# A recurrence in which VectorE's loop is cut one stage later and one update swaps its two waits

## Chip, core and metric

One core of a Trainium2 chip. The metric is the device time of one execution in microseconds (us), as the median of several runs.

## What is computed

The kernel runs four residual layers on `x` (16 batches, 128 time steps, 256 features) with a condition vector `cond`:

```python
x = x + attention_0(x, cond)      # masked attention, 16 heads
x = x + gru(cond, x)              # scan over the 128 steps, 256 features
x = x + rk4(cond, cond, x)        # scan over the 128 steps, 256 features
x = x + attention_3(x, cond)      # 16 batches, 16 heads
```

The change touches the third line. Each of its 128 steps is a Runge-Kutta step of order four, so the derivative is evaluated four times, each time at a state that the one before has made:

```python
def _derivative(q, p, drive, coupling, bias):
    i_couple = jnp.tanh(q) @ coupling.T
    dq = q - q ** 3 / 3.0 - p + drive + i_couple + bias
    dp = EPSILON * (q + ALPHA - BETA * p)
    return (dq, dp)
# _rk4_step: dq1..dq4 at q, q + DT/2*dq1, q + DT/2*dq2, q + DT*dq3
q_next = q + DT / 6.0 * (dq1 + 2 * dq2 + 2 * dq3 + dq4)
```

The GRU of line two feeds the drive of line three, so step t of the Runge-Kutta scan and step t + 2 of the GRU run side by side.

## The kernel before

The features lie on the partitions (two groups of 128) and the 16 batches beside them, so nearly every tile of the recurrence is 128 x 32. Each engine has its own instruction list, written out by hand; between engines, and between dependent instructions of one engine, stand waits on semaphores. There is no scheduler: the order in the code is the order of execution.

One step has four stages, 0 to 3. In each stage TensorE multiplies `tanh(q)` by the coupling matrix. The hyperbolic tangent is split into a high part, `tanh_hi`, which ScalarE makes (line 817), and a low part, `tanh_lo`, which VectorE makes by a subtraction (`tanh_low`, line 1213); `coupling_high` (line 540) and `coupling_low` (line 547) are the two sets of products. ScalarE also makes `tanh_full` (line 818) and `q_squared` (line 819). Meanwhile VectorE makes the part of the next state that needs no products: `cubic_term` (line 1217) and `make_stage_base` (line 1221), whose result is `stage_base`. When both the products (`coupling_ready`) and the base (`stage_base_ready`) are there, `update_q` (line 1224) adds them, once into PSUM for ScalarE (printed in a profile as `bank<-bank,stage_base`) and once into SBUF (`q_state<-bank,stage_base`). The first of the two releases ScalarE's next `tanh_hi`, and so the next stage.

Between these, VectorE carries the linear sums of the later stages (`start_linear`, `add_linear`, printed as `bank<-p_state,drive_scaled`, `bank<-q_clipped,bank` and `bank<-q_state,bank`), the second variable (`p_next`, `p_state`, fed by GpSimd's `p_sum`), and the GRU's elementwise work (`h_low`, `times_reset`, `candidate_input`, `keep_part`, `lose_part`, `new_h`). TensorE has the GRU's products behind the products of stages 0 to 2.

Each helper's wait is a call ahead of an instruction. Where an instruction has two, the builder lets the instruction itself carry the one that is written first and puts the other on a semaphore instruction of its own just ahead of it, which VectorE's queue works off by itself. A wait value that depends on the loop counter needs a register, and so register instructions; several in a row become one fused register instruction (FUSED_REGOPS in a profile, ISA in a listing).

VectorE's list is `first_part` (line 1236) and `last_part` (line 1268) in turn. `first_part(t)` holds stages 0 and 1 of step t, `last_part(t)` stages 2 and 3. Five steps are written out, then a hardware loop of 30 passes (line 1325) holds four steps, each as `last_part(t)` and `first_part(t + 1)`, and the end is written out again. So 29 times VectorE's queue jumps back from behind stage 1 of one step to stage 2 of the same step. The loops of the other engines are separate from this one.

Of the kernel before, what the change touches and what calls it, by code (L numbers as in the profile page):

```python
# [67 lines left out]
def cond_resid_kernel(nc, x_cbn, x_seq, cond_rows, cond_t, wq_t, wk_t, wv_t, b0, w_ih, w_hh, b_ih, b_hh, b_hn,  # L68
                      coupling_t, bias_t, w_emb, b_emb, g_norm, w_qkv, g_q, g_k, w_out, identity_in, identity16_in, row_consts_in, stack_in, select_in, out):
    ctx = ExitStack()  # L70
    with ctx:
# [3 lines left out]
        def sem(name):  # L75
            return ctx.enter_context(nc.semaphore(name))
# [122 lines left out]
        stage_base_ready = sem("stage_base_ready")  # L199
        b_hn_rows_ready = sem("b_hn_rows_ready")  # L200
        coupling_ready = sem("coupling_ready")
# [155 lines left out]
        def coupling_sum(s):  # L357
            return bank[s % 2][:, 0:32]
# [7 lines left out]
        def q_psum(s):  # L366
            return bank[4 + s % 2][:, 0:32]
        tanh_full = bank[6][:, 0:64].rearrange("p (s n) -> p s n", s=2)

        with nc.Block() as block:  # L370
# [730 lines left out]
            def _(dve):  # L1101
# [84 lines left out]
                def times_reset(tau):  # L1186
                    dve.wait_ge(cand_products_ready, tau + 1)
                    stt(reset_times, reset_tanh[:], 1.0, cand_psum, ALU.add, ALU.mult).then_inc(reset_times_ready, 1)

                def candidate_input(tau, p):  # L1190
                    dve.wait_ge(reset_times_ready, tau + 1)
                    stt(cand_in[:], reset_times, 0.5, cand_row[:, p]).then_inc(cand_in_ready, 1)
                h_flat = h_tile[:].rearrange("p k b -> p (k b)")

                def keep_part(tau):
                    dve.wait_ge(update_gate_ready, tau + 1)
                    V.tensor_tensor(kept_part[:], update_gate[:], h_flat, ALU.mult)

                def lose_part(ready):
                    stt(lost_part, update_gate[:], -1.0, cand_tile[:], ALU.add, ALU.mult).then_inc(ready, 1)  # L1200
# [12 lines left out]
                def tanh_low(t, s):  # L1213
                    dve.wait_ge(tanh_full_ready, t * 4 + s + 1)
                    V.tensor_tensor(tanh_lo[:, s % 2], tanh_full[:, s % 2], tanh_hi[:, s % 2], ALU.subtract).then_inc(tanh_lo_ready, 1)  # L1215

                def cubic_term(t, s):
                    dve.wait_ge(q_squared_ready, t * 4 + s + 1)
                    stt(cubic[:, s % 2], q_squared[:, s % 2], -3 * stage_rows[s][s + 1] / a[s], q_psum(s), ALU.add, ALU.mult).then_inc(cubic_ready, 1)

                def make_stage_base(t, s):
                    stt(stage_base[:, s % 2], cubic[:, s % 2], -a[s] / 3, linear[:, s]).then_inc(stage_base_ready, 1)

                def update_q(t, s):
                    dve.wait_ge(coupling_ready, t * 4 + s + 1)
                    dve.wait_ge(stage_base_ready, t * 4 + s + 1)
                    stt(q_psum(s + 1), coupling_sum(s), a[s], stage_base[:, s % 2]).then_inc(q_psum_ready, 1)
                    stt(q_state[:, (s + 1) % 4], coupling_sum(s), a[s], stage_base[:, s % 2]).then_inc(q_state_ready, 1)

# [3 lines left out]
                def add_linear(j, i, value):  # L1233
                    return stt(linear[:, j], value, stage_rows[j][i + 1], linear[:, j])

                def first_part(t, p, g, has_new_h=True):
# [15 lines left out]
                    make_stage_base(t, 0)  # L1252
                    start_linear(1)
                    update_q(t, 0)

                    start_linear(2)
# [7 lines left out]
                    add_linear(2, 0, q_clipped[:, p])  # L1264
                    add_linear(3, 0, q_clipped[:, p])
                    update_q(t, 1)

                def last_part(t, p, g, prep):

                    dve.wait_ge(q_state_ready, t * 4 + 3)  # L1270
                    add_linear(2, 1, q_state[:, 1])
                    add_linear(3, 1, q_state[:, 1])
                    tanh_low(t, 2)
                    cubic_term(t, 2)
                    if g:
                        times_reset(t + 2)
                    dve.wait_ge(cubic_ready, t * 4 + 3)
                    make_stage_base(t, 2)
                    if g:
                        candidate_input(t + 2, p)  # L1280
                    add_linear(3, 2, q_state[:, 2])
                    update_q(t, 2)

                    if prep:
                        dve.wait_ge(p_sum_ready, t + 1)
                        dve.wait_ge(q_state_ready, t * 4 + 4)
                        stt(p_next[:], q_state[:, 3], p_row[4], p_sum[:]).then_inc(p_next_ready, 1)
                    tanh_low(t, 3)
                    cubic_term(t, 3)
                    if prep:  # L1290
                        dve.wait_ge(p_next_ready, t + 1)
                        V.tensor_scalar(p_state[:], p_next[:], CLAMP - P_SHIFT, -CLAMP - P_SHIFT, ALU.min, ALU.max).then_inc(p_state_ready, 1)
                    dve.wait_ge(cubic_ready, t * 4 + 4)
                    make_stage_base(t, 3)
                    if g:
                        keep_part(t + 2)
                        lose_part(lost_part_ready)
                    update_q(t, 3)
# [23 lines left out]
                for t in range(5):  # L1322
                    last_part(t, t % 2, True, True)
                    first_part(t + 1, (t + 1) % 2, True)
                with nc.Fori(0, (T - 8) // 4, engines=(mybir.EngineType.DVE,)) as u:
                    for i in range(4):
                        last_part(u * 4 + (5 + i), (5 + i) % 2, True, True)
                        first_part(u * 4 + (6 + i), i % 2, True)
                last_part(T - 3, 1, True, True)
                first_part(T - 2, 0, False)  # L1330
                last_part(T - 2, 0, False, True)
# [167 lines left out]
```

## Time and profile before

| | before |
|---|---|
| median of 3 runs | 1272.27 us (1268.02 to 1272.41) |
| the profiled execution, its own time | 1274.74 us |
| its span, first to last instruction | 1273.0 us |
| attention of layer 0 and the GRU's input products | 0 to about 374 us |
| the recurrence, 128 steps | about 374 to 1001 us |
| norm and attention of layer 3 | about 1001 to 1273 us |

In the profile VectorE is called DVE, ScalarE ACT, TensorE PE (its weight loads PEld), GpSimd POOL. Work of the engine's queue alone (register, branch and semaphore instructions) is marked DVEq and not counted as busy. A row of a timeline gives the start and the duration, which overlap: VectorE starts an instruction about 0.10 us after the one before it, while each lasts about 0.19 us until its result is written.

### The profile page before, as it was taken

Reading aid. Unit: us, or ns where it says so; the run is one execution under the profiler, and the core shown is the slowest. Engines: PE = TensorE matmul, PEld = TensorE weight load, DVE = VectorE, ACT = ScalarE, POOL = GpSimd, SP = SyncE. Lnnn points to the kernel's source line nnn. Section 1 sums busy time; section 2 is a strip of 40 time slices with the busy share of each in tenths; the row PEclk is TensorE's granted clock in tenths of the full one; section 3 lists DMA queues with packets and bytes.
Section 4 is the critical chain, followed back from the end, with each engine's and each line's share of the span. In section 5 each row is a group of like instructions: output and inputs, shape, how many; then the busy total and the mean of one; then the engine's idle time right before and its main releaser. Section 6 shows DMA issues by size and latency. Waiting matters only on the chain.

```text
span 1273.0 us, 58404 instructions
## 1 busy us (share of the span) xinstructions
PE 1058.7 (83%) x20209; PEld 803.1 (63%) x20209; DVE 1009.0 (79%) x5919; ACT 779.9 (61%) x4134; POOL 454.2 (36%) x1232
## 2 busy tenths in 40 slices
PE   2998888887988888888888888888888779888887
PEld 1444444443457777777777777777777656666766
DVE  0768888785359999999999999999999447777674
ACT  1568788786246666666666666666666337776664
POOL 2446665653412323232323232323222134433440
PEclk9999999999875555555555555555555568888886
DMA  8000000000000000000000000000000000000000
GB/s 316 17 2 2 2 2 2 2 2 1 1 2 2 0 0 0 0 0 0 0 0 0 0 0 0 0 0 0 0 0 0 1 1 6 13 8 8 11 10 14
DMA packets 10854, 13.48 MB, mean 11 GB/s; under 512 B 6036, under 2 KB 8728, under 8 KB 10648
## 3 DMA queue, kind: packets, MB, share of 16 engines
q1 hardware_dynamic: 10792, 12.67, 2.9%
q8 instruction: 37, 0.61, 0.2%
q14 instruction: 25, 0.20, 0.1%
HBM read 10.57 MB, written 2.10 MB: 10 GB/s over the span
## 4 chain that ended last, share of the span: by engine, by line
DVE 43%; PE 33%; ACT 12%; issue 9%; POOL 1%; DMA 1%; SPq 1%; DVEq 0%; ACTq 0%; POOLq 0%
DVE bank L1184 16%; DVE stage_base L1184 6%; PE bank L460 6%; DVE tanh_lo L1215 5%; DVE cubic L1184 4%; PE bank L638 4%; PE bank L527 3%; DVE q_state L1184 3%; PE bank L439 3%; ACT bank L818 3%; PE bank L668 3%; DVE negmax L1128 3%; ACT tanh_hi L817 2%; ACT probs_t L753 2%; PE bank L661 2%
## 5 line engine op out<-in xcount | busy, mean ns | idle before, releaser
L544 PE MATMUL bank<-tanh_hi,coupling_parts 128*128 128x16 f16 x6144 | 250.4, 176 | 100.2 <-ACT tanh_hi L817 81.2
L544 PEld LDWEIGHTS bank<-tanh_hi,coupling_parts 128*128 128x128 bf16 x6144 | 203.9, 105 | 142.2 <-ACT tanh_hi L817 118.7
L817 ACT ACTIVATE tanh_hi<-bank 128x32 f16<-128x32 f32 x512 | 100.9, 197 | 246.1 <-DVE bank L1184 246.1
L1128 DVE TENSOR_REDUCE negmax<-bank 128x2 f32<-128x512 f32 x256 | 170.5, 688 | 66.2 <-PE bank L439 65.2
L558 PE MATMUL bank<-h_split,w_hh_parts 128*128 128x16 f16 x4608 | 205.6, 175 | 2.4 <-DVE h_split L1211 2.3
L558 PEld LDWEIGHTS bank<-h_split,w_hh_parts 128*128 128x128 bf16 x4608 | 177.6, 105 | 4.2 <-DVE h_split L1211 2.7
L1053 POOL TENSOR_TENSOR p_pairs<-p_terms 128x32 f32<-128x32 f32 x127 | 31.8, 251 | 399.9 <-ACT p_terms L829 399.9
L753 ACT ACTIVATE probs_t<-bank 128x512 f32<-128x512 f32 x256 | 149.0, 601 | 20.0 <-PE bank L444 19.1
L560 PE MATMUL bank<-h_split,w_hh 128*128 128x16 f16 x1536 | 154.1, 174 | 0.0
L1084 POOL TENSOR_TENSOR qk_rstd<-qk_mean,minus_half 128x32 f32<-128x32 f32 x16 | 86.8, 5427 | 127.5 <-DVE qk_mean L1349 127.5
L550 PE MATMUL bank<-tanh_lo,coupling 128*128 128x16 f16 x2048 | 130.7, 174 | 0.6
L819 ACT ACTIVATE q_squared<-bank 128x32 f32<-128x32 f32 x512 | 116.9, 228 | 0.0
L1215 DVE TENSOR_TENSOR tanh_lo<-bank,tanh_hi 128x32 f16<-128x32 f32 x512 | 97.8, 191 | 4.9 <-ACT bank L818 0.3
L560 PEld LDWEIGHTS bank<-h_split,w_hh 128*128 128x128 f16 x1536 | 100.4, 104 | 0.0
L1184 DVE SCALAR_TENSOR_TENSOR bank<-bank,stage_base 128x32 f32<-128x32 f32 x512 | 99.5, 194 | 0.2
L1184 DVE SCALAR_TENSOR_TENSOR stage_base<-cubic,bank 128x32 f32<-128x32 f32 x512 | 95.7, 187 | 4.6
L818 ACT ACTIVATE bank<-bank 128x32 f32<-128x32 f32 x512 | 98.7, 193 | 0.0
L1184 DVE SCALAR_TENSOR_TENSOR bank<-p_state,drive_scaled 128x32 f32<-128x32 f32 x512 | 98.3, 192 | 0.0
L444 PE MATMUL bank<-q_max_rows,k_rows 32*128 32x256 f16 x512 | 97.0, 288 | 1.1 <-ACT probs_t L753 1.1
L550 PEld LDWEIGHTS bank<-tanh_lo,coupling 128*128 128x128 f16 x2048 | 94.2, 104 | 3.4 <-DVE tanh_lo L1215 0.3
L439 PE MATMUL bank<-k_rows,qk_rows 32*128 32x256 f16 x512 | 92.6, 292 | 3.3 <-DVE negmax L1128 2.8
L1184 DVE SCALAR_TENSOR_TENSOR q_state<-bank,stage_base 128x32 f32<-128x32 f32 x512 | 92.0, 180 | 0.2 <-issue 0.2
(168 smaller groups left out, 2800.6 us busy)
## 6 DMA issues: line engine op xcount, KB each, us to landing
mask_rows<-in_cond_rows_dram SPq DMA_DIRECT2D x4, 512.0 KB, 7.5
SEQ<-in_x_seq_dram SPq DMA_DIRECT2D x1, 2048.0 KB, 14.9
out_dram<-v_batch SPq DMA_DIRECT2D x16, 128.0 KB, 1.7
cand_all<-in_x_cbn_dram SPq DMA_DIRECT2D x3, 512.0 KB, 7.6
w_hh_sb<-in_w_hh_dram SPq DMA_DIRECT2D x1, 768.0 KB
w_ih_sb<-in_w_ih_dram SPq DMA_DIRECT2D x1, 768.0 KB
w_qkv_sb<-in_w_qkv_dram SPq DMA_DIRECT2D x1, 768.0 KB
cand_all<-in_x_cbn_dram SPq DMA_DIRECT2D x2, 256.0 KB, 4.0
```

Source lines behind the costliest of these rows:

```text
L439: return mm(bank[i % 3][:, qc * N:(qc + 1) * N], qk_rows[rows, u % 4, 0, qc * 128:(qc + 1) * 128], k_rows[rows, u % 6], start=(qc == 0), s ...
L544: mm(bank[s % 2][:, m * B:(m + 1) * B], coupling_parts[:, part, k, m * 128:(m + 1) * 128], tanh_hi[:, s % 2, k * B:(k + 1) * B], start=(pa ...
L550: i = mm(bank[s % 2][:, m * B:(m + 1) * B], coupling_16[:, k, m * 128:(m + 1) * 128], tanh_lo[:, s % 2, k * B:(k + 1) * B], start=False, s ...
L558: mm(dst, w_hh_parts[:, part, k, columns], h_split[:, k, 0], start=(first and k == 0 and part == 0), stop=False, skip_group_check=True)
L560: i = mm(dst, w_hh_16[:, k, columns], h_split[:, k, 1], start=False, stop=(k == KC - 1), skip_group_check=True)
L753: nc.scalar.activation(probs0_t[:, i % 8].rearrange("p c q -> p (c q)"), bank[3 + i % 2][:], ACT.Exp).then_inc(probs0_t_ready, 1)
L817: activation(tanh_hi[:, s % 2], q_psum(s), ACT.Tanh).then_inc(tanh_hi_ready, 1)
L818: activation(tanh_full[:, s % 2], q_psum(s), ACT.Tanh).then_inc(tanh_full_ready, 1)
L819: activation(q_squared[:, s % 2], q_psum(s), ACT.Square).then_inc(q_squared_ready, 1)
L1128: nc.vector.tensor_reduce(negmax0[:, u % 2, :, j], bank[i % 3][:].rearrange("p (c k) -> p c k", c=KC), AXIS_X, ALU.max, negate=True).then_ ...
L1184: stt = lambda o, i0, sc, i1, op0=ALU.mult, op1=ALU.add: V.scalar_tensor_tensor(out=o, in0=i0, scalar=sc, in1=i1, op0=op0, op1=op1)
L1215: V.tensor_tensor(tanh_lo[:, s % 2], tanh_full[:, s % 2], tanh_hi[:, s % 2], ALU.subtract).then_inc(tanh_lo_ready, 1)
```

## The change

It has two parts. First, `update_q` asks for its two waits in the other order when the stage is 0. Second, the code of stage 2 is moved from the start of `last_part` to the end of `first_part`. The calls stay as they are, so the work comes in the same sequence, but the loop's body now begins with stage 3 and ends with stage 2.

```diff
                 def update_q(t, s):
-                    dve.wait_ge(coupling_ready, t * 4 + s + 1)
-                    dve.wait_ge(stage_base_ready, t * 4 + s + 1)
+                    if s == 0:
+                        dve.wait_ge(stage_base_ready, t * 4 + s + 1)
+                        dve.wait_ge(coupling_ready, t * 4 + s + 1)
+                    else:
+                        dve.wait_ge(coupling_ready, t * 4 + s + 1)
+                        dve.wait_ge(stage_base_ready, t * 4 + s + 1)
...
                     update_q(t, 1)
 
-                def last_part(t, p, g, prep):
-
                     dve.wait_ge(q_state_ready, t * 4 + 3)
                     add_linear(2, 1, q_state[:, 1])
...
                     update_q(t, 2)
+
+                def last_part(t, p, g, prep):
 
                     if prep:
                         dve.wait_ge(p_sum_ready, t + 1)
```

On VectorE, the update of stage 0 inside the loop, before. In brackets stand the semaphores that an instruction waits for, in the queue's order: the first on the semaphore instruction ahead of it, the last carried by the instruction.

```order
L1211 TENSOR_TENSOR h_split<-h_tile,h_split 128x2x16 [waits h_hi_ready]
L1184 SCALAR_TENSOR_TENSOR stage_base<-cubic,bank 128x32 [waits linear0_ready]
L1184 SCALAR_TENSOR_TENSOR bank<-p_state,drive_scaled 128x32
L1184 SCALAR_TENSOR_TENSOR bank<-bank,stage_base 128x32 [waits stage_base_ready,coupling_ready]
L1184 SCALAR_TENSOR_TENSOR q_state<-bank,stage_base 128x32
```

The same place on VectorE in the changed kernel:

```order
L1211 TENSOR_TENSOR h_split<-h_tile,h_split 128x2x16 [waits h_hi_ready]
L1184 SCALAR_TENSOR_TENSOR stage_base<-cubic,bank 128x32 [waits linear0_ready]
L1184 SCALAR_TENSOR_TENSOR bank<-p_state,drive_scaled 128x32
L1184 SCALAR_TENSOR_TENSOR bank<-bank,stage_base 128x32 [waits coupling_ready,stage_base_ready]
L1184 SCALAR_TENSOR_TENSOR q_state<-bank,stage_base 128x32
```

Nothing moved here but the two waits: the semaphore instruction now asks for the products, and the update carries the wait for its base.

On VectorE, the entry of the loop before, to which the queue also jumps back (from stage 1's update, the two rows ahead of the branch; the fused instruction makes five register values):

```order
L1184 SCALAR_TENSOR_TENSOR bank<-bank,stage_base 128x32 [waits stage_base_ready,coupling_ready]
L1184 SCALAR_TENSOR_TENSOR q_state<-bank,stage_base 128x32
L1325 UNCONDITIONAL_BRANCH
L1325 ISA
L1184 SCALAR_TENSOR_TENSOR bank<-q_state,bank 128x32 [waits q_state_ready]
L1184 SCALAR_TENSOR_TENSOR bank<-q_state,bank 128x32
L1215 TENSOR_TENSOR tanh_lo<-bank,tanh_hi 128x32 [waits tanh_full_ready]
```

The entry of the loop in the changed kernel, behind stage 2's update; there are two fused instructions of three values each, and the second waits for GpSimd's sum:

```order
L1184 SCALAR_TENSOR_TENSOR bank<-bank,stage_base 128x32 [waits stage_base_ready,coupling_ready]
L1184 SCALAR_TENSOR_TENSOR q_state<-bank,stage_base 128x32
L1329 UNCONDITIONAL_BRANCH
L1329 ISA
L1290 ISA [waits p_sum_ready]
L1184 SCALAR_TENSOR_TENSOR p_next<-q_state,p_sum 128x32 [waits q_state_ready]
L1215 TENSOR_TENSOR tanh_lo<-bank,tanh_hi 128x32 [waits tanh_full_ready]
```

The jump moved from in front of two linear sums and a low part to in front of `p_next` and a low part. The lists of TensorE, ScalarE, GpSimd's recurrence and SyncE are as before.

## Rows read from the trace of the kernel before

**Rows 1.** Windows view, the recurrence: start:end, length, busy time by engine, granted clock.

```profile
374.00:1001.00 627.00, 526.59 (x14986) 475.92 (x14982) 600.56 (x5102) 380.98 (x3176) 175.66 (x764) 0.50 0.00 0
```

**Rows 2.** Waits view, the recurrence: who waited for whom, total, times, longest.

```profile
ACT tanh_hi L817 <- DVE bank L1184: 246.1, 511, 0.9
...
DVE bank L1184 <- DVE q_state L1184: 7.6, 29, 0.3
```

**Rows 3.** Timeline, VectorE, stage 0 of step 69: start, duration, engine, line, operation.

```profile
711.63 0.19 DVE L1184 SCALAR_TENSOR_TENSOR bank<-q_clipped,bank 128x32 f32<-128x32 f32 x1
...
711.85 0.19 DVE L1184 SCALAR_TENSOR_TENSOR stage_base<-cubic,bank 128x32 f32<-128x32 f32 x1
711.96 0.19 DVE L1184 SCALAR_TENSOR_TENSOR bank<-p_state,drive_scaled 128x32 f32<-128x32 f32 x1
712.14 0.20 DVE L1184 SCALAR_TENSOR_TENSOR bank<-bank,stage_base 128x32 f32<-128x32 f32 x1
```

**Rows 4.** Timeline, VectorE, base and update of stage 0 in steps 0 and 127.

```profile
373.97 0.19 DVE L1184 SCALAR_TENSOR_TENSOR stage_base<-cubic,bank 128x32 f32<-128x32 f32 x1
...
374.26 0.20 DVE L1184 SCALAR_TENSOR_TENSOR bank<-bank,stage_base 128x32 f32<-128x32 f32 x1
...
996.13 0.19 DVE L1184 SCALAR_TENSOR_TENSOR stage_base<-cubic,bank 128x32 f32<-128x32 f32 x1
...
996.42 0.20 DVE L1184 SCALAR_TENSOR_TENSOR bank<-bank,stage_base 128x32 f32<-128x32 f32 x1
```

**Rows 5.** Timelines, TensorE and ScalarE, stages 0 and 1 of step 69.

```profile
711.68 0.25 PE L550 MATMUL bank<-tanh_lo,coupling 128*128 128x16 f16 x4
...
712.18 0.20 PE L560 MATMUL bank<-h_split,w_hh 128*128 128x16 f16 x2
712.23 0.31 PE L558 MATMUL bank<-h_split,w_hh_parts 128*128 128x16 f16 x6
712.39 0.20 PE L560 MATMUL bank<-h_split,w_hh 128*128 128x16 f16 x2
712.63 0.22 PE L544 MATMUL bank<-tanh_hi,coupling_parts 128*128 128x16 f16 x2
...
712.38 0.20 ACT L817 ACTIVATE tanh_hi<-bank 128x32 f16<-128x32 f32 x1 [0.56 <-DVE bank L1184]
```

**Rows 6.** Timeline, VectorE, stages 1 to 3 across a jump back; then without one.

```profile
713.33 0.19 DVE L1184 SCALAR_TENSOR_TENSOR bank<-bank,stage_base 128x32 f32<-128x32 f32 x1
...
713.87 0.29 DVE L1184 SCALAR_TENSOR_TENSOR bank<-q_state,bank 128x32 f32<-128x32 f32 x2 [0.26 <-DVE q_state L1184]
714.07 0.18 DVE L1215 TENSOR_TENSOR tanh_lo<-bank,tanh_hi 128x32 f16<-128x32 f32 x1
...
714.69 0.19 DVE L1184 SCALAR_TENSOR_TENSOR bank<-bank,stage_base 128x32 f32<-128x32 f32 x1
...
715.01 0.19 DVE L1184 SCALAR_TENSOR_TENSOR p_next<-q_state,p_sum 128x32 f32<-128x32 f32 x1
715.24 0.19 DVE L1215 TENSOR_TENSOR tanh_lo<-bank,tanh_hi 128x32 f16<-128x32 f32 x1
...
715.90 0.19 DVE L1184 SCALAR_TENSOR_TENSOR bank<-bank,stage_base 128x32 f32<-128x32 f32 x1
...
718.37 0.19 DVE L1184 SCALAR_TENSOR_TENSOR bank<-bank,stage_base 128x32 f32<-128x32 f32 x1
...
718.91 0.19 DVE L1215 TENSOR_TENSOR tanh_lo<-bank,tanh_hi 128x32 f16<-128x32 f32 x1
...
719.56 0.19 DVE L1184 SCALAR_TENSOR_TENSOR bank<-bank,stage_base 128x32 f32<-128x32 f32 x1
```

**Rows 7.** Source view, VectorE's fused register instructions: count, ns least/median/most, first and last start.

```profile
L1325 DVEq FUSED_REGOPS  x30: 85/85/98, 400.0 to 968.5; - x30
...
L1240 DVEq FUSED_REGOPS  x120: 46/46/53, 402.4 to 985.3; - x120
```

**Rows 8.** DMA view from 402 to 988 us, by queue: packets, MB, share.

```profile
q14 instruction: 2, 0.02, 0.0%
```

## The prediction

> **What bounds the kernel now.** The change lies in the recurrence, so the windows view comes first: it takes 627 of the 1273 us, and VectorE is busy in 600.56 of them [rows 1]. The engines are a ring, though, and a busy share says little in a ring. What counts is who waits for whom, and that is the waits view: ScalarE's `tanh_hi` waits 511 times for VectorE's update, 246.1 us in all [rows 2]. With 128 steps of four stages that is nearly every stage. So whatever makes an update start earlier starts the next stage earlier, and a microsecond on VectorE's way to an update is a microsecond of the run. The third view is the timeline of VectorE around the two places that the change touches. In it I look at the distance from the end of what an instruction waits for to its start.
>
> **The swapped waits.** In stage 0 of step 69 the base starts at 711.85 and ends at 712.04; the update starts at 712.14, so 0.10 us behind the end of its base [rows 3]. The instruction in between started at 711.96, and VectorE takes a new instruction about every 0.10 us, so it could have taken the update from 712.06. The products were there first: the last four matmuls end at 711.68 + 0.25 = 711.93, 0.11 us ahead of the base [rows 5]. So the base is what ends the wait, and it is asked for by the semaphore instruction that stands alone ahead of the update.
>
> What does a carried wait cost in the same place? The base itself has one, for the linear sum, with one instruction in between as well: that sum starts at 711.63 and ends at 711.82, and the base starts at 711.85, 0.03 us later [rows 3]. The semaphore instruction ahead of the update will then wait for the products, which came 0.11 us ahead of the base. It passes while the base is still being written, and the update starts 0.03 instead of 0.10 us behind the base: 0.07 us earlier. The rows are rounded to 0.01, so 0.06 to 0.08.
>
> Steps 0 and 127 show the same 0.29 us from the start of the base to that of the update as step 69 does, 374.26 - 373.97 and 996.42 - 996.13 [rows 4]; the pattern stands in all 128 steps, inside the loop and outside. The term is 128 x 0.07 = 9.0 us less, between 7.7 and 10.2.
>
> It counts only if the next wait does not take it. The next links are ScalarE and TensorE. ScalarE sat idle for 0.56 us before its `tanh_hi` at 712.38 [rows 5], so it can start 0.07 earlier. TensorE's next coupling products start at 712.63, 0.05 us behind the end of `tanh_hi` (712.58). Ahead of them stand the GRU's products, whose last pair starts at 712.39 [rows 5]. An earlier such pair starts at 712.18 and the matmuls behind it at 712.23, so a pair holds the engine's entry for 0.05 us and TensorE is free at 712.44, 0.19 us before it is needed [rows 5]. The cover is wider than the gain. Everything behind the update on VectorE in stage 1 depends on it or follows it in order, so the step as a whole gets shorter by the 0.07.
>
> **The moved jump.** The queue jumps back 29 times, and each time the first linear sum of stage 2 finds VectorE idle, 7.6 us in all, 0.26 each [rows 2, 6]. From stage 1's update at 713.33 to stage 2's at 714.69 it takes 1.36 us; without a jump it takes 719.56 - 718.37 = 1.19 us [rows 6]. So a jump costs 0.17 us there, 29 x 0.17 = 4.9 us. The low part is 0.20 us late (0.74 us behind the update instead of 0.54) and 0.03 of that is regained by the next update, since the instructions behind it close up [rows 6].
>
> After the change the jump stands behind stage 2's update; call its start U. Without a jump `p_next` starts at U + 0.32 (715.01) and the low part at U + 0.55 (715.24) [rows 6]. Between them lies slack: the two are 0.23 apart and need only 0.10. With the jump the first instruction of the body started 0.54 us behind the update (713.87) [rows 6]. That included a fused register instruction of five values, 85 ns; one of two values takes 46 ns [rows 7], so 13 ns for a value more, and one of three about 59 ns, an estimate from these two rows. The new entry has two of three, 118 ns for 85, and a gap of some 0.03 us between them: 0.06 later. So `p_next` starts at about U + 0.60 and the low part at U + 0.70, 0.15 us late. With the same 0.03 regained, 0.12 us remain where there were 0.17: 29 x 0.05 = 1.5 us less.
>
> The bounds: if the second register instruction costs nothing, the low part is 0.09 late, 0.06 remain, and 29 x 0.11 = 3.2 us are saved. If it costs twice the 0.06 and nothing is regained, the low part is 0.21 late and 29 x 0.04 = 1.2 us are lost. I take 1.5, as it stands on the durations of [rows 7]. The wait for GpSimd's sum, now on the second register instruction, is no new one: `p_next` at 715.01 has waited for it before, and that is earlier than U + 0.54.
>
> **Sum.** 9.0 + 1.5 = 10.5 us less. Against the profiled execution, 1274.74 us, that is 1264.2; the median of the runs lies 2.5 us below that execution, so 1272.27 - 10.5 = **1261.8 us**. The terms' bounds give 6.5 to 13.4 us less, 1258.9 to 1265.8.
>
> **Rivals.** *No difference between a wait that stands alone and one that is carried, or the gain is swallowed on the way.* Then only the jump counts and the time is 1272.27 - 1.5 = 1270.8. For it speaks that the last GRU matmuls, read by their ends, hold TensorE until 712.59, which would leave 0.04 instead of 0.19 us of cover [rows 5]; against it, that TensorE starts matmuls long before the ones ahead have ended, and that the 0.10 and 0.03 us stand side by side in one stage. 7 in 100. The Trainium skill ("VectorE: DVE Perf Modes", section "The DRAIN you can't avoid") has a rule on this side: a row of copies takes the same with a semaphore behind each as with one behind the last, so "the semaphore costs nothing extra". By that rule the sum would be 1.5 us alone. The trace does not agree for a wait: the update starts 0.08 us after VectorE could have taken it [rows 3].
>
> *The products come last.* The swap loses as soon as the products of stage 0 arrive after the base: the semaphore instruction then waits for them and the 0.07 us come on top. In the worst case all 128 do: 9.0 us more, 1.5 less, 1279.8 us. The products are 0.11 us ahead [rows 5], and nothing ahead of them is delayed by the change; the low part that starts them is the same. 3 in 100.
>
> *The jump is dearer in its new place*, for instance because the queue has to fetch the body's first instructions anew. Taking the idle 0.26 us a second time, 29 x 0.26 = 7.5 us come back, and the time is 1269.3. Against it: between 402 and 988 us, in which all jumps lie, only two packets of instructions were moved [rows 8], and the body starts only some ten instructions later. 5 in 100. The Trainium skill ("Runtime: NRT & Kernel Launch", section "Instruction fetch mechanics") says that a taken branch whose target is outside the two blocks that the engine holds forces a fetch by DMA before work goes on. By that rule this rival comes true if the new entry and the jump fall into different blocks; the trace of before shows no such fetch.
>
> **Numbers.** The forecast has 85 in 100. A measurement of this kernel can tell about 0.5% from no change, 6.4 us, so faster means below 1265.9: 0.85 for faster. Within 0.5% lie the first and the third rival, 0.12; slower is the second, 0.03. The range takes the bounds of the terms, 1258.9 to 1265.8, and widens them for the scatter of three runs, which reached 4.3 us below their median and hardly above it: 1256.5 to 1266.5.
>
> **What will show it.** In the profile after, the update of stage 0 should start 0.03 us behind the end of its base and 0.22 behind its start, where it was 0.29. The step without a jump should be 0.07 us shorter, with stages 1 to 3 as long as before. The row of 29 idle times should name `p_next`, and stage 2's update to stage 3's should take about 1.33 us across a jump, with stage 1's to stage 2's back at 1.19. The prediction is wrong if the update moves but `tanh_hi` on ScalarE or the products on TensorE do not, if the products end the wait in stage 0, or if the distance across a jump grows beyond 1.42 us.

## The result, and the profile after

The changed kernel takes 1262.49 us (median of 22 runs, 1252.81 to 1279.27), the kernel before 1272.61 us in 22 runs beside it: a ratio of 0.992, with a 95% interval of 0.9894 to 0.9946. That is 10.1 us less. The forecast was 10.5 us less and 1261.8 us. Three runs of the changed kernel and two of the one before lie over 1.5% above the fastest of their kernel, and the ratio, here and below, is of the other runs.

The profiled executions of the two kernels differ by more, 1274.74 to 1255.59 us. The rest of that difference lies outside the recurrence, in parts that the change doesn't touch: the first update of the recurrence starts anywhere between 366 and 375 us in the profiles of the ten kernels here. Why was not followed. So the profiles are compared over one stretch, from the first update of the recurrence to the last. The view of one tile gives its ends. A row there is line, engine, operation and count, then least, median and greatest duration in ns, then the first and the last start in us. Before:

```profile
L1184 DVE SCALAR_TENSOR_TENSOR bank<-bank,stage_base x512: 189/193/200, 374.3 to 1000.0; 128x32 f32<-128x32 f32 x171
```

After:

```profile
L1184 DVE SCALAR_TENSOR_TENSOR bank<-bank,stage_base x512: 189/193/200, 366.1 to 981.9; 128x32 f32<-128x32 f32 x171
```

625.7 us have become 615.8: 9.9 us less. The starts of these 512 updates also show in which stage the time went. Summed over the 128 steps (127 for the last column), the time from one stage's update to the next is, in us:

| | 0 to 1 | 1 to 2 | 2 to 3 | 3 to 0 | all |
|---|---|---|---|---|---|
| before | 152.16 | 157.35 | 153.46 | 162.73 | 625.70 |
| after | 151.95 | 152.15 | 157.86 | 153.81 | 615.78 |

The last column is where the swapped waits act: 8.9 us less. The jump left the second column and came back in the third: 5.2 less, 4.4 more, 0.8 us gained.

**The swapped waits.** Timeline of VectorE in stage 0 of step 69, after, to be laid beside [rows 3]:

```profile
698.42 0.19 DVE L1184 SCALAR_TENSOR_TENSOR stage_base<-cubic,bank 128x32 f32<-128x32 f32 x1
698.52 0.19 DVE L1184 SCALAR_TENSOR_TENSOR bank<-p_state,drive_scaled 128x32 f32<-128x32 f32 x1
698.64 0.20 DVE L1184 SCALAR_TENSOR_TENSOR bank<-bank,stage_base 128x32 f32<-128x32 f32 x1
```

The base ends at 698.61 and the update starts at 698.64, 0.03 us later, where it was 0.10. Step 69 is no exception: by the unrounded starts in the traces, all 128 updates of stage 0 start 0.033 to 0.035 us behind the end of their base, where it was 0.103 to 0.105. The products end at least 0.09 us ahead of the base in all 128, before and after.

The traces also show what the 0.10 us are made of. The source view of the semaphore instruction ahead of an update, before (count, least, median and greatest ns, first and last start):

```profile
L1226 DVEq EVENT_SEMAPHORE  x512: 21/21/21, 374.2 to 999.9; - x171
```

In stage 0 of before it starts 39 ns behind the end of the base, takes 21, and the update starts 45 ns behind its end (medians of 128). After, it waits for the products and starts 60 ns ahead of the end of the base, so none of the three is left on the way. TensorE and ScalarE at the same place, beside [rows 5]:

```profile
698.25 0.25 PE L550 MATMUL bank<-tanh_lo,coupling 128*128 128x16 f16 x4
...
698.95 0.20 PE L560 MATMUL bank<-h_split,w_hh 128*128 128x16 f16 x2
699.12 0.49 PE L544 MATMUL bank<-tanh_hi,coupling_parts 128*128 128x16 f16 x12
```

```profile
698.87 0.20 ACT L817 ACTIVATE tanh_hi<-bank 128x32 f16<-128x32 f32 x1 [0.49 <-DVE bank L1184]
```

The products end at 698.50, still 0.11 us ahead of the base. `tanh_hi` waits 0.49 us instead of 0.56, and the next coupling products start 0.05 us behind its end (699.07), as before. The last GRU pair starts 0.17 us ahead of them, where it was 0.24. The gain of 0.07 has come out of the idle time on ScalarE and TensorE, and both still have some left.

**The moved jump.** Timeline of VectorE from stage 2's update to stage 3's, after, across a jump back:

```profile
701.01 0.19 DVE L1184 SCALAR_TENSOR_TENSOR bank<-bank,stage_base 128x32 f32<-128x32 f32 x1
...
701.63 0.19 DVE L1184 SCALAR_TENSOR_TENSOR p_next<-q_state,p_sum 128x32 f32<-128x32 f32 x1 [0.34 <-DVE q_state L1184]
701.74 0.18 DVE L1215 TENSOR_TENSOR tanh_lo<-bank,tanh_hi 128x32 f16<-128x32 f32 x1
...
702.36 0.19 DVE L1184 SCALAR_TENSOR_TENSOR bank<-bank,stage_base 128x32 f32<-128x32 f32 x1
```

`p_next` starts 0.62 us behind the update, the low part 0.73, and the next update 1.35, against 1.21 without a jump [rows 6]. The source view of the two fused register instructions (count, least, median and greatest ns, first and last start):

```profile
L1329 DVEq FUSED_REGOPS  x30: 62/63/63, 392.7 to 952.1; - x30
```

```profile
L1290 DVEq FUSED_REGOPS  x30: 64/64/65, 392.8 to 952.2; - x30
```

The waits of the recurrence, after, beside [rows 2]:

```profile
ACT tanh_hi L817 <- DVE bank L1184: 232.8, 511, 0.8
...
DVE p_next L1184 <- DVE q_state L1184: 10.0, 29, 0.4
```

ScalarE waits 13.3 us less for the update. The 29 idle times behind the jump now stand ahead of `p_next` and have grown from 7.6 to 10.0 us, though the run is shorter: the idle time is longer and lies where more of it is covered.

### The profile page after: what moved, and what is told of

The parts are those of the page before. It is cut to its first block, busy times and chain, and to the rows that moved or that the text cites. A ratio compares the mean times of both kernels' runs of the same rounds, so it can differ in the third digit from the quotient of the medians.

```text
span 1253.8 us, 58404 instructions
## 1 busy us (share of the span) xinstructions
PE 1040.3 (83%) x20209; PEld 794.3 (63%) x20209; DVE 999.2 (80%) x5919; ACT 782.5 (62%) x4134; POOL 454.3 (36%) x1232
## 4 chain that ended last, share of the span: by engine, by line
DVE 44%; PE 32%; ACT 12%; issue 9%; POOL 1%; DMA 1%; SPq 1%; DVEq 0%; ACTq 0%; POOLq 0%
DVE bank L1184 16%; PE bank L460 6%; DVE stage_base L1184 6%; DVE tanh_lo L1215 4%; DVE cubic L1184 4%; DVE q_state L1184 4%; PE bank L638 4%; PE bank L527 3%; DVE negmax L1128 3%; PE bank L668 3%; PE bank L439 3%; ACT bank L818 3%; ACT probs_t L753 2%; ACT tanh_hi L817 2%; PE bank L661 2%
```

## The experiments

Diffs are against the changed kernel. What decides is the stretch from the first to the last update, since whole times scatter by more than most of the effects.

### One part at a time

With the swap alone, the loop is cut where it was:

```diff
                     add_linear(3, 0, q_clipped[:, p])
                     update_q(t, 1)
 
+                def last_part(t, p, g, prep):
+
                     dve.wait_ge(q_state_ready, t * 4 + 3)
...
                     update_q(t, 2)
 
-                def last_part(t, p, g, prep):
-
                     if prep:
```

> Only the waits of stage 0's update are swapped; the loop is cut where it was. The theory (a wait that ends last costs 0.07 us more when it stands alone ahead of an instruction than when the instruction carries it) expects the update of stage 0 to start 0.03 us behind the end of its base in all 128 steps, and the stretch from the first to the last update of the recurrence, 625.7 us before, to fall by 9.0 to 616.7, with the 29 jumps still at 1.36 us from stage 1's update to stage 2's. The whole time falls by 9.0 to about 1263.5. The rival (the moved jump gave the gain, the swap nothing) expects 625.7 and no change.

With the move alone, the waits are those of before:

```diff
                 def update_q(t, s):
-                    if s == 0:
-                        dve.wait_ge(stage_base_ready, t * 4 + s + 1)
-                        dve.wait_ge(coupling_ready, t * 4 + s + 1)
-                    else:
-                        dve.wait_ge(coupling_ready, t * 4 + s + 1)
-                        dve.wait_ge(stage_base_ready, t * 4 + s + 1)
+                    dve.wait_ge(coupling_ready, t * 4 + s + 1)
+                    dve.wait_ge(stage_base_ready, t * 4 + s + 1)
```

> Only stage 2 is moved; the waits stand as before. The changed kernel's trace says that the jump costs 0.15 us in its new place against 0.17 plus 0.01 before, so the theory expects 0.8 us less in the recurrence, 624.9 us from first to last update, which cannot be told from no change by the whole time. My prediction on record had 1.5 us. The rival (the move gave the gain) expects about 616 us.

The view of the tile, swap alone:

```profile
L1184 DVE SCALAR_TENSOR_TENSOR bank<-bank,stage_base x512: 189/193/200, 374.6 to 991.6; 128x32 f32<-128x32 f32 x171
```

Move alone:

```profile
L1184 DVE SCALAR_TENSOR_TENSOR bank<-bank,stage_base x512: 190/193/200, 369.3 to 994.5; 128x32 f32<-128x32 f32 x171
```

The swap alone gives 617.0 us, 8.7 less than before, and the move alone 625.1 (from the unrounded starts), 0.6 less. Unrounded, 8.65 and 0.56 add up to 9.2, and the whole change gave 9.9, so the parts add up to within 0.7 us. Stage by stage the swap alone takes 8.8 us out of "3 to 0" (153.93) and leaves the rest; the move alone leaves that column as before (162.83) and moves the jump's 5 us from the second column to the third. The timelines show the same distances, the base to the update of stage 0 with the swap alone:

```profile
707.56 0.19 DVE L1184 SCALAR_TENSOR_TENSOR stage_base<-cubic,bank 128x32 f32<-128x32 f32 x1
...
707.78 0.20 DVE L1184 SCALAR_TENSOR_TENSOR bank<-bank,stage_base 128x32 f32<-128x32 f32 x1
```

With the move alone:

```profile
706.59 0.19 DVE L1184 SCALAR_TENSOR_TENSOR stage_base<-cubic,bank 128x32 f32<-128x32 f32 x1
...
706.88 0.20 DVE L1184 SCALAR_TENSOR_TENSOR bank<-bank,stage_base 128x32 f32<-128x32 f32 x1
```

0.22 and 0.29 us: the order of the two waits sets it, wherever the loop is cut. Whole times: the move alone 1272.83 us, a ratio of 0.9977 (0.9929 to 1.0025), no difference that can be told. The swap alone took 1256.30, 1264.84, 1278.69 and 1279.03 us in its four runs, too few and too far apart to tell by themselves; its stretch is what counts.

### The products made late, without and with the swap

To turn the order of arrival round, the low part of stage 0 is put behind the base's inputs, so the products come last. Once with the waits of before (the diff of the move alone, and this), once with the swap (this alone):

```diff
                     start_linear(0).then_inc(start0_ready, 1)
-                    tanh_low(t, 0)
                     dve.wait_ge(q_squared_ready, t * 4 + 1)
...
                         h_low(t + 1)
+                    tanh_low(t, 0)
                     dve.wait_ge(linear0_ready, t + 1)
```

> The changed kernel with the old order of the waits, and the low part of stage 0 moved from the third place of the stage to right ahead of the base, so that the products end after the base: the standalone wait is then for the base, the carried one for the products. From the rows: the low part starts 0.4 us later, its products end 0.25 us behind the base, and the update follows the products by about 0.03 us, some 0.25 us later than before, 128 times: about 32 us slower than before, near 1304 us.

> The same late low part, with the swapped waits: the standalone wait is for the products, which now end last. The theory expects the swap to lose here what it gained there: the update 0.07 us later than in the kernel with the old order of waits, 128 x 0.07 = 9.0 us slower than that one, near 1313 us. The rival (the swap is better whatever comes last, or a carried wait for an engine's own result is the cheap one) expects no difference or a gain between the two.

Both are slower, since the products are late; what counts is the difference of the two. Late products with the waits of before, VectorE and TensorE:

```profile
720.09 0.18 DVE L1184 SCALAR_TENSOR_TENSOR stage_base<-cubic,bank 128x32 f32<-128x32 f32 x1
...
720.54 0.20 DVE L1184 SCALAR_TENSOR_TENSOR bank<-bank,stage_base 128x32 f32<-128x32 f32 x1 [0.16 <-PE bank L550]
```

```profile
720.23 0.27 PE L550 MATMUL bank<-tanh_lo,coupling 128*128 128x16 f16 x4 [0.24 <-DVE tanh_lo L1215]
```

Late products with the swap:

```profile
719.96 0.18 DVE L1184 SCALAR_TENSOR_TENSOR stage_base<-cubic,bank 128x32 f32<-128x32 f32 x1
...
720.48 0.20 DVE L1184 SCALAR_TENSOR_TENSOR bank<-bank,stage_base 128x32 f32<-128x32 f32 x1 [0.24 <-PE bank L550]
```

```profile
720.10 0.28 PE L550 MATMUL bank<-tanh_lo,coupling 128*128 128x16 f16 x4 [0.24 <-DVE tanh_lo L1215]
```

The products end at 720.50 and 720.38, and the update starts 0.04 us behind them without the swap, 0.10 with it. By the unrounded starts it is 0.037 to 0.039 and 0.107 to 0.108 us in all 128 steps. The stretch is 655.9 us without and 664.3 with, so the swap costs 8.4 us here; in "3 to 0" it is 193.06 against 201.98, 8.9 more. Whole times agree: 1306.46 and 1316.16 us, ratios of 1.0253 (1.0172 to 1.0334) and 1.0335 (1.026 to 1.041). So a wait that stands alone costs the 0.07 us for both things waited for here, VectorE's own base and TensorE's products, provided that it is the last to be met; whether the swap gains or loses depends on which of the two comes last.

### The swap in all stages

```diff
                 def update_q(t, s):
-                    if s == 0:
-                        dve.wait_ge(stage_base_ready, t * 4 + s + 1)
-                        dve.wait_ge(coupling_ready, t * 4 + s + 1)
-                    else:
-                        dve.wait_ge(coupling_ready, t * 4 + s + 1)
-                        dve.wait_ge(stage_base_ready, t * 4 + s + 1)
+                    dve.wait_ge(stage_base_ready, t * 4 + s + 1)
+                    dve.wait_ge(coupling_ready, t * 4 + s + 1)
```

> The changed kernel with the waits swapped in all four stages. In stages 1 to 3 of the changed kernel the products arrive 0.09 to 0.11 us ahead of the update and the base some 0.10 to 0.12 ahead, and the update starts as soon as VectorE takes its next instruction, so neither order ends the wait: the theory expects 0 to 0.02 us more in each of the 384 updates, 615.8 to 623 us from the first update of the recurrence to the last, against 615.8 in the changed kernel. The rival (a standalone wait for the base costs 0.07 us everywhere) expects 384 x 0.07 = 27 us less, 589 us.

```profile
L1184 DVE SCALAR_TENSOR_TENSOR bank<-bank,stage_base x512: 191/199/200, 370.9 to 988.4; 128x32 f32<-128x32 f32 x171
```

617.6 us from the unrounded starts, 1.8 more than the changed kernel (the single run took 1264.65 us). In stages 1 to 3 two instructions stand between the base and its update, so when VectorE comes to the update its base is there already (in stage 1 it starts 0.11 us behind the end of its base in either order), and there is no wait to make cheaper. This part of the change is worth something in stage 0 alone, where one instruction stands between.

### The jump behind stage 0

```diff
                     start_linear(1)
                     update_q(t, 0)
 
+                def last_part(t, p, g, prep):
+
                     start_linear(2)
...
                     update_q(t, 2)
 
-                def last_part(t, p, g, prep):
-
                     if prep:
```

> The changed kernel with the loop's body cut behind stage 0, so that three linear sums stand between the jump and the low part of stage 1. The theory (a jump costs what it delays the low part: the first instruction 0.54 us behind the update, plus 0.10 for each instruction ahead of the low part, less the 0.55 at which the low part starts without a jump, less 0.03 regained) expects 0.54 + 0.30 - 0.55 - 0.03 = 0.26 us for each jump, 29 times, against 0.15 in the changed kernel: 3.2 us more, 619.0 us from the first update of the recurrence to the last. The rival (a jump costs the same wherever it stands) expects 615.8.

Timeline of VectorE from stage 0's update to stage 1's across a jump, and behind it the same in a step without one:

```profile
685.70 0.20 DVE L1184 SCALAR_TENSOR_TENSOR bank<-bank,stage_base 128x32 f32<-128x32 f32 x1
...
686.16 0.20 DVE L1184 SCALAR_TENSOR_TENSOR bank<-p_state,drive_scaled 128x32 f32<-128x32 f32 x1 [0.17 <-issue]
...
687.13 0.19 DVE L1184 SCALAR_TENSOR_TENSOR bank<-bank,stage_base 128x32 f32<-128x32 f32 x1
...
700.31 0.20 DVE L1184 SCALAR_TENSOR_TENSOR bank<-bank,stage_base 128x32 f32<-128x32 f32 x1
...
701.50 0.19 DVE L1184 SCALAR_TENSOR_TENSOR bank<-bank,stage_base 128x32 f32<-128x32 f32 x1
```

1.43 against 1.19 us: a jump costs 0.24 here, although VectorE is idle for it only 0.17. Three linear sums stand ahead of the low part, and all of them are pushed back. The stretch is 619.3 us, 3.55 more than with the jump behind stage 2 (the single run took 1264.63 us). That the expected 0.26 came out so nearly was in part luck. The first sum starts 0.46 us behind the update and not 0.54, as only one register move of 36 ns stands ahead of it; a fused register instruction of 75 ns stands behind it, and the second sum starts 0.15 us behind the first and not 0.10 (unrounded records of step 65). So the place of the jump counts, by what stands between it and the next low part: 0.24 with three sums, 0.18 with two ((157.35 - 152.15) / 29, before), 0.15 with `p_next` alone ((157.86 - 153.46) / 29, after). The least idle time is the dearest. The three places differ in their register instructions too, so that the number of sums alone sets the cost is not shown.

### Fewer jumps with a longer body

If each jump costs 0.15 us, a body of eight steps should save 15 of them, and one of 24 steps 25:

```diff
-                with nc.Fori(0, (T - 8) // 4, engines=(mybir.EngineType.DVE,)) as u:
-                    for i in range(4):
-                        last_part(u * 4 + (5 + i), (5 + i) % 2, True, True)
-                        first_part(u * 4 + (6 + i), i % 2, True)
+                with nc.Fori(0, (T - 8) // 8, engines=(mybir.EngineType.DVE,)) as u:
+                    for i in range(8):
+                        last_part(u * 8 + (5 + i), (5 + i) % 2, True, True)
+                        first_part(u * 8 + (6 + i), i % 2, True)
```

> The changed kernel with eight steps in the loop's body, 15 passes and 14 jumps back. If a jump costs 0.15 us wherever its target lies, 15 jumps fewer are 2.3 us less: 613.5 us from first to last update. The rival (a body of some 410 instructions no longer lies whole in the queue, so that each pass fetches) expects more packets of instructions in the recurrence and a dearer jump: with 0.3 us more for each of 15 passes 618 us, and more if a fetch by DMA is waited for.

The same with 24 in place of 8:

> The changed kernel with 24 steps in the loop's body, 5 passes and 4 jumps back, some 1,230 instructions. Without fetching, 25 jumps fewer are 3.8 us less: 612.0 us from first to last update. With it, the two hold-ups of 0.2 to 0.3 us that the straight code of before shows (in steps 5 and 126) come about once in five steps, 24 times 0.2 to 0.3, and the sum is 615 to 620 us; more if the jumps wait for a fetch.

Neither saved time. The rival with the fetches came true in both, and it had been priced far too low, at 0.3 us for each pass. Timeline of VectorE at a jump, body of eight steps:

```profile
436.67 0.19 DVE L1184 SCALAR_TENSOR_TENSOR bank<-bank,stage_base 128x32 f32<-128x32 f32 x1
...
439.85 0.19 DVE L1184 SCALAR_TENSOR_TENSOR p_next<-q_state,p_sum 128x32 f32<-128x32 f32 x1 [2.89 <-issue]
...
440.58 0.19 DVE L1184 SCALAR_TENSOR_TENSOR bank<-bank,stage_base 128x32 f32<-128x32 f32 x1
```

`p_next` starts 3.18 us behind the update instead of 0.62, and the whole distance is 3.91 us instead of 1.35. VectorE's waits over the recurrence and the DMA view from 402 to 988 us (queue, packets, MB, share), body of eight:

```profile
DVE p_next L1184 <- issue: 40.4, 14, 3.1
DVE bank L1184 <- issue: 3.7, 15, 0.3
```

```profile
q14 instruction: 70, 0.57, 0.3%
```

Body of 24:

```profile
DVE p_next L1184 <- issue: 11.6, 4, 3.0
DVE bank L1184 <- issue: 2.5, 10, 0.3
```

```profile
q14 instruction: 54, 0.44, 0.3%
```

The changed kernel, same stretch:

```profile
q14 instruction: 3, 0.02, 0.0%
```

Every jump now waits for 2.9 us, 14 times with the body of eight and 4 times with that of 24, and the instruction queue moves 70 and 54 packets where it moved 3. The stretch is 656.3 us with eight (40.5 more) and 628.8 with 24 (13.0 more); the single runs took 1302.63 and 1273.67 us. From one jump to the next VectorE's queue works off 205 instructions with the body of four steps and 405 with that of eight. What was jumped to had been kept in the first and had to be brought in again in the second: in the traces a packet of instructions starts 0.9 to 1.2 us behind the end of each of these 18 branches, and the body's first instruction 2.7 to 3.0 us behind it. A jump that fetches costs 2.6 us more than one that does not (3.91 - 1.35 = 2.56).

Besides the jumps, VectorE is held up at places in straight code, 15 and 10 times by the second rows, up to 0.3 us each. With the body of eight the column "2 to 3", where the jump stands, takes 35.4 of the 40.5 us, and "3 to 0", where these places lie, 5.0. A packet of instructions starts 0.6 to 1.0 us behind each of them in the traces, so they stand where the queue asks for more of its program; why VectorE stops there was not tried apart.

The Trainium skill ("Runtime: NRT & Kernel Launch", section "Instruction fetch mechanics") says that an engine holds two blocks of 256 instructions and that a taken branch to a target outside them has to wait for a fetch. The runs agree on the wait. On the size they differ: in the straight code of the body of 24 steps a packet of 8 KB comes about every 128 instructions of VectorE. How many are held no run shows, beyond that the jump over 205 did not wait and the one over 405 did.

## Why the prediction was right

**What bounds the kernel.** Right. Each update of stage 0 started 0.07 us sooner behind its base, and the whole ring with it; TensorE and ScalarE gave the time up out of their own waits. By the medians of the steps, "3 to 0" went from 1.28 to 1.21 us and no other distance moved by more than 0.003, as forecast for a step without a jump. The whole times alone would not show this so closely: their interval is 6.9 to 13.5 us less, and that they meet the forecast to 0.7 us is in part luck. The stretch carries it.

**The swap: 9.0 us forecast, 8.9 measured** ("3 to 0", 162.73 to 153.81; 8.8 with the swap alone). The update starts 0.03 us behind the end of its base, and 0.22 behind its start, as forecast from the carried wait of the base itself. The cover on TensorE held, 0.19 us forecast for a gain of 0.07: the products still start 0.05 us behind `tanh_hi`.

**The jump: 1.5 us forecast, 0.8 measured.** The mechanism was right, the size was not. `p_next` was put at U + 0.60 and the low part at U + 0.70; they started at 0.62 and 0.73. The two fused instructions take 63 and 64 ns, not 59 each, and the second starts 56 ns behind the end of the first in the records of step 69, where I had put some 30. Some 0.02 us of that came back, as the branch ended 0.01 us sooner behind the update and `p_next` followed its register instruction 0.01 us sooner. The low part then follows `p_next` by 0.11 us, not 0.10. The 0.03 us regained were right (0.18 late at the low part, 0.15 at the update). So a jump costs 0.15 instead of 0.12 us, and in its old place it cost 0.18 by the sums, where one step had given 0.17: 29 x 0.03 is 0.9, in place of 29 x 0.05. The bounds, 3.2 gained to 1.2 lost, held it, and the distance across a jump was 1.35 us where 1.33 was forecast.

**First rival, no difference between the two kinds of wait.** Refuted three times: by the 0.22 and 0.29 us of the two kernels with one part each, by the sign that turns when the products come last, and by the stretch of the move alone, 0.6 us from before. The Trainium skill's rule that a semaphore costs nothing extra ("VectorE: DVE Perf Modes", section "The DRAIN you can't avoid") is told there of a signal behind each instruction; for a wait that stands alone and is the last one met, the runs show 0.07 us.

**Second rival, the products last.** It did not come to be, the products are 0.11 us ahead as before. Its price was right: 9.0 us forecast if all 128 stages were turned round, 8.4 to 8.9 measured when they were.

**Third rival, a jump that has to fetch.** It did not come to be either: 3 packets of instructions instead of 2, and in neither trace does one start between the first jump and the last. But its price was a mistake in the prediction. I priced it at the idle time of a jump taken twice, 0.26 us, since no row of before showed a fetch. The body of eight steps shows 2.6 us, so the rival would have been 29 x 2.6 = 75 us and far on the side of slower, not 7.5. The chance was low for a good reason, the body being nearly where it was and unchanged in length; but the range left out a loss ten times as large as I thought, and the price should have been called open at its upper end. Its condition was wrong as well: it asked whether the entry and the jump fall into different blocks, while what counted in the runs is whether the target is still held. With a packet for about every 128 instructions, the 205 of this body come in at least two, and its jumps did not wait.

**What stays open.** Of the 9.9 us in the profiles, the two parts measured by themselves give 9.2. The rest is spread over the columns in tenths, 0.2 us in "0 to 1" among them; columns that no edit touches differ by up to 0.4 us between the kernels here. It was not followed.

## What to carry to other kernels

Where an instruction waits for two things, let it carry the wait that is met last, and put the other ahead of it on its own: read the two ends in the trace, since the gain turns into an equal loss if the order is wrong, and there is none where neither is waited for. Put a loop's jump where the work behind it has most slack ahead of the next engine that waits, count the register instructions at its entry, and judge the place by the distance between the updates, not by the idle time at the jump. Before a loop's body is made longer to save jumps, ask whether it still fits in what the queue keeps: here 14 jumps that had to fetch cost 40 us (the column "2 to 3" is 193.22 us with the body of eight, 153.46 with no jump in it), where 29 that did not cost 4.4 (29 x 0.15).

## What the runs showed of the hardware

A jump back to a body that is no longer held costs VectorE 2.6 us more than one to a body that is (body of eight steps against four), seventeen times the 0.15 us that a jump costs on the path otherwise. A jump that needs no fetch is mostly the way from the branch to the body: in step 69 of the changed kernel the branch ends 0.22 us before the first fused instruction starts, of 0.34 us idle. Fused register instructions take 46, 63 and 85 ns for two, three and five values ([rows 7] and the source view above), so by an estimate from these three about 13 ns a value behind a start of some 20 (63 - 46 = 17 for the third value, 85 - 63 = 22 for two more); the two in a row at the new entry cost more than their sum, by the 56 ns between, and the second of them carries a wait.
